# A four-layer graph network on one core: the 25 node tiles taken in another order

## What was changed

```diff
 CAPS = [41, 24, 22, 21, 20, 19, 19, 18, 18, 17, 17, 17, 16, 16, 15, 15, 14, 14, 14, 13, 13, 12, 11, 10, 9]
-RANKS = [*range(TILES - 2, 0, -2), *range(0, TILES, 2)]
+RANKS = [23, 22, 21, 20, 19, 18, 17, 16, 15, 13, 12, 11, 10, 9, 7, 6, 5, 4, 2, 1, 0, 3, 8, 14, 24]
 SLOTS = [CAPS[r] for r in RANKS]
```

## The program it belongs to

```python
edge_index = jnp.stack([src, dst])
h = jnp.maximum(_layernorm(x), 0.0)
x = x + L0(h, edge_index, ...)                  # softmax attention, 4 heads, then a batch norm
h = jnp.maximum(_layernorm(x), 0.0)
x = x + L1(h, edge_index, edge_attr_128, ...)   # segment_sum(x_comb[src], dst), two matrices
h = jnp.maximum(_layernorm(x), 0.0)
x = x + L2(h, src, dst, edge_attr_4, ...)       # two mesh convolutions, then attention, 8 heads
h = jnp.maximum(_layernorm(x), 0.0)
x = x + L3(h, edge_index, edge_attr_16, ...)    # segment_sum((x @ W)[src] * (edge_attr @ edge_w), dst)
```

## Where the time went without the edit

| | before |
|---|---|
| median of three runs | 3913.66 us (3909.62 to 3914.83) |
| the profiled execution, its own time | 3915.15 us |
| span of the profile | 3912.7 us |
| GpSimd (POOL) busy | 2590.2 us, 66% |
| VectorE (DVE) busy | 2216.7 us, 57% |
| TensorE (PE) busy | 1804.5 us, 46% |
| ScalarE (ACT) busy | 612.5 us, 16% |
| granted TensorE clock, mean | 0.684 of full speed |

### Its profile

How to read it: one execution, slowest core, us unless ns; L and a number is a source line. 1 busy time by engine, 2 the same in 40 slices (tenths; PEclk the granted TensorE clock), 3 DMA queues, 4 the chain that set the end, 5 groups by cost and what they waited for, 6 DMA issues and landing times. The chain is left out here.

```text
span 3912.7 us, 24218 instructions
## 1 busy us (share of the span) xinstructions
PE 1804.5 (46%) x6337; PEld 1034.9 (26%) x6338; DVE 2216.7 (57%) x4773; ACT 612.5 (16%) x1634; POOL 2590.2 (66%) x2732
## 2 busy tenths in 40 slices
PE   0234432443210011776676676676343345544553
PEld 0222221222100000443454343454222223221221
DVE  5657664666432233786797786797565678111111
ACT  0122221222100000232222222222000001000000
POOL 0277755774477776777773777773777674677776
PEclk9856655666555555788787887787566566676776
DMA  2133324333122322222221223221334432122321
GB/s 52 53 93 90 95 69 64 95 81 78 49 56 55 54 56 50 53 56 54 53 56 32 56 60 55 56 58 37 105 105 104 90 108 76 49 53 52 53 53 44
DMA packets 139466, 255.16 MB, mean 65 GB/s; under 512 B 51672, under 2 KB 83907, under 8 KB 139322
## 3 DMA queue, kind: packets, MB, share of 16 engines
q0 software_dynamic: 98960, 233.47, 25.0%
q1 hardware_dynamic: 40362, 20.09, 1.9%
HBM read 236.81 MB, written 16.55 MB: 65 GB/s over the span
## 5 line engine op out<-in xcount | busy, mean ns | idle before, releaser
L1284 POOL DMA_INDIRECT rows<-convolution_rows,sources x850 | 815.8, 960 | 325.7 <-issue 255.7
L154 POOL DMA_INDIRECT rows<-second_rows,sources x425 | 401.3, 944 | 205.8 <-issue 129.2
L154 POOL DMA_INDIRECT rows<-attention_rows,sources x425 | 402.9, 948 | 200.3 <-issue 128.6
L706 POOL DMA_INDIRECT rows<-first_rows,source_rows x425 | 402.3, 947 | 182.2 <-issue 128.0
L154 POOL DMA_INDIRECT rows<-last_rows,sources x425 | 401.3, 944 | 170.4 <-issue 129.2
L1757 DVE TENSOR_TENSOR rows<-rows,edge_weights 128x1024 f32<-128x1024 f32 (+6 forms) x65 | 66.7, 1027 | 444.1 <-DMA rows<-last_rows,sources 442.2
L1310 PE MATMUL node<-one_over_count,messages 128*128 128x128 f32 x1700 | 282.1, 344 | 52.0 <-ACT messages L1367 52.0
L1144 DVE TENSOR_REDUCE acc<-rows 128x128 f32<-128x1792 f32 (+15 forms) x25 | 94.8, 3792 | 359.9 <-DMA rows<-second_rows,sources 359.9
L1310 PEld LDWEIGHTS node<-one_over_count,messages 128*128 128x128 f32 x1700 | 278.3, 259 | 76.3 <-ACT messages L1367 69.8
L1297 PE MATMUL message<-conv_edge_w,meta_T 128*128 128x512 f32 (+3 forms) x468 | 255.5, 631 | 83.8 <-DVE messages L1428 77.1
L1728 PE MATMUL edge_weights<-L_edge_w,meta_T 128*128 128x512 f32 (+3 forms) x234 | 160.7, 826 | 244.3 <-DVE rows L1757 241.3
(11 more groups left out here) (374 smaller groups left out, 3753.0 us busy)
## 6 DMA issues: line engine op xcount, KB each, us to landing
rows<-convolution_rows,sources POOLq DMA_INDIRECT x850, 2.5
rows<-first_rows,source_rows POOLq DMA_INDIRECT x425, 2.6
rows<-second_rows,sources POOLq DMA_INDIRECT x425, 2.5
rows<-attention_rows,sources POOLq DMA_INDIRECT x425, 2.8
rows<-last_rows,sources POOLq DMA_INDIRECT x425, 2.5
convolution_rows<-new_rows SPq DMA_DIRECT2D x50, 64.0 KB, 1.6
attention_rows<-new_rows SPq DMA_DIRECT2D x25, 128.0 KB
own_projection<-x_by_degree SPq DMA_DIRECT2D x1, 1700.0 KB, 9.5
```

The lines of the kernel that those rows point to most:

```text
L154: nc.gpsimd.indirect_dma_start(out=G[:, at[t] + f - OFF[t], 0:width], out_offset=None, in_=table, in_offset=bass.IndirectOffsetOnAxis(ap=K ...
L706: nc.gpsimd.indirect_dma_start(out=G[:, at[t] + f - OFF[t], :], out_offset=None, in_=K.t0, in_offset=bass.IndirectOffsetOnAxis(ap=raw[:, f ...
L1284: nc.gpsimd.indirect_dma_start(out=G[:, uat[u] + k, :], out_offset=None, in_=K.tb[i], in_offset=bass.IndirectOffsetOnAxis(ap=K.idx[:, f0 + ...
```

## Expected

The prediction took GpSimd's issue to bound the six gathering stages, with the order moving only ring waits and VectorE's remaining work at stage ends. It summed 3913.7 + 22 + 4 + 10 = 3950 us, range 3927 to 3968 us.

## Measured

About level: a run takes 0.28% more time than it did.

| | before | after |
|---|---|---|
| median of nine runs | 3911.26 us (3907.3 to 3915.47) | 3921.93 us (3919.36 to 3925.66) |
| ratio | | 1.0028, 95% interval 1.0017 to 1.0038 |
| the profiled execution, its own time | 3915.15 us | 3921.61 us |
| span of the profile | 3912.7 us | 3917.6 us |
| POOL, DVE, PE busy | 2590.2, 2216.7, 1804.5 us | 2590.9, 2217.6, 1802.6 us |

What follows compares the result with a forecast made beforehand.

Steps and rivals of the forecast that it cites:

- The issue rate of GpSimd as the bound: Six gathering stages: GpSimd's issue binds at 1.25 us a slot, and the order leaves each stage's 425 slots unchanged.
- First attention layer, +22 us: First attention layer: three tiles in a row, not two, need the tile just before them; some comes back, +22 us.
- its strongest way to the other side: First-layer waits share one lag, the new one only shortening the next two, and tails gain: 3912 us; no difference 0.07.
- Attention of the third layer, +4 us: Third layer's attention: 21 slots instead of 22 before the wait, +1.25 us, plus waits in the flat rise; +4 us.
- Convolutions, +10 us: Two convolution passes: VectorE leaves the 41-slot tile late and only four tiles follow; +5 us each, +10 us.
- Sum and product passes, 0: Sum and product passes: rings of 96 and an idle VectorE, so no change, 0 us.

## Afterwards

### Why the prediction had the sign and missed the size

The forecast was +36 us in three terms, and the measured change is +10.7 us (3911.26 to 3921.93, ratio 1.0028, interval 1.0017 to 1.0038).

The main cause of the loss is the late place of the tile of 41 slots, and what it costs is VectorE's lag at the end of the two convolutions. There GpSimd has issued its last gather and stands until VectorE and TensorE are done. With this one tile moved back from place 20 to place 13 and the rest of the new order kept, the kernel took 3911.8 us, no different from before (ratio 1.0000, 0.9991 to 1.0009), and GpSimd's idle time at the two ends fell from 49.7 and 50.6 us to 42.9 and 42.8 us; the waits for a ring place in the third layer's attention took 6.6 us of that gain back. With this one tile moved late in the old order, to place 21, the ends grew from 48.4 and 49.9 us to 61.8 and 61.2 us, and the kernel took 3924.8 us (ratio 1.0038, 1.0025 to 1.0052), although the first layer ended 21.6 us earlier.

**The issue rate of GpSimd as the bound, which the order can't change.** This held. GpSimd is busy for 2590.9 us against 2590.2 us, and the change lies in its idle time alone.

**First attention layer, +22 us.** This step failed, and it makes most of the miss. The list of waits was right: the tiles of 24, 41 and 21 slots each waited for the ring place of the tile just before, where only two tiles had done so. The failing step was to add a new wait to the old ones, with only "some" coming back. The two waits of 28.0 and 25.3 us (53.3 us) became three of 16.3, 14.3 and 23.7 us (54.2 us), and the next gathering stage started 0.9 us later. While GpSimd stands at the new wait, VectorE goes on, and the source lookups of the large tile, which used to run into the next wait, are now done while GpSimd gathers. Two runs show that the wait by itself is nearly free: taken out of the changed kernel, the next wait grew from 14.3 to 26.7 us, the next stage began only 3.9 us earlier, and the kernel was no faster (ratio to before 1.0033, against 1.0028 with the wait); put into the kernel before, the next wait shrank from 28.0 to 12.9 us and the time rose by a ratio of 1.0008 (0.9998 to 1.0017). The prediction named this as its strongest way to the other side, and gave it too little weight.

**Attention of the third layer, +4 us.** The direction was right and the term too large. The wait behind the large tile grew from 18.5 to 21.5 us, with 21 slots in between instead of 22; the tiles of the flat rise waited 1.0 and 1.2 us, where a wait of 3.3 us went away. The waits of that stage for a ring place rose by 1.9 us (21.8 to 23.7 us), and the stage from its first gather to that of the next by 0.4 us (594.5 to 594.8 us).

**Convolutions, +10 us.** The mechanism was right: VectorE leaves the large tile late, and only tiles with many slots give it time to catch up. In the trace of before, VectorE took 17.7 us from the first message of a tile of 14 slots to that of the next tile, and 15.7 us for a tile of 11; the gathers at 1.27 us a slot take 17.7 and 13.9 us.

The size was near. In the two profiles the ends grew by 1.3 and 0.7 us only, and that comparison is unfair. In the profile of before, TensorE's sum of the 41 slots took 10.8 and 11.1 us in the two convolutions and VectorE waited for it; after the change it took 9.3 us in both, and VectorE didn't. Pairs with the same time of that sum can be had from two profiles with the old order and three with the new, which differ otherwise in the first layer alone. With the slow sum an end is 48.4 to 49.9 us in the old order and 52.5 to 53.9 us in the new; with the fast sum it is 45.9 us against 49.7 to 50.7 us. So the new order costs about 4 us at each end, some 8 us for both. This is an estimate from ten convolution passes. It is also a difference of two larger effects: with the tile of 41 slots at place 13, near its old place 12, the ends of the new order are 42.9 and 42.8 us, below those of the old order. The rest of the new order shortens the ends, and the late tile takes more than that back.

**Sum and product passes, 0.** This held within 1 us: `sum_pass` issued its gathers in 530.5 us before and 530.4 us after, the last pass in 530.6 and 530.5 us.

What stays open: the spans of the two profiles differ by 4.9 us, the medians by 10.7 us. By stage the 4.9 us are 0.9 us in the first layer, 0.2 in `sum_pass`, 1.1 and 1.3 in the convolutions, 0.4 in the third layer's attention and 1.0 in the last pass. The profiled execution of before, at 3915.15 us, is near the top of the range of nine others (3907.3 to 3915.47), and no profile of that kernel shows one from the bottom. The different time of TensorE's sum would account for most of the gap between the two figures, as it hides some 6 us of the 8 us at the ends; but these rest on few profiles.

### What to carry to other kernels

Waits of one engine on another that lies behind it are not terms of a sum: ask what the other engine does during a new wait, and take off what it would have done in the next one. A wait is worth money only if taking it away lets both engines run at once; here taking out one of three waits made the kernel no faster, and taking out all three, through 24 more places in a ring, made it 31 to 34 us faster. Where a pass ends with a barrier, put the largest tile early enough that tiles follow it in which the engine behind can catch up (here those of more than 14 slots); but look also at which tile needs its place in each ring, because both ends of that trade showed up here (convolution ends 14.6 us shorter, ring waits 6.6 us longer).

### What the runs showed of the hardware

The same instructions in the same order had different granted TensorE clocks from one kernel to another, and the difference went through to the end of the stage. Just behind the 41-slot tile of the first convolution, the changed kernel and the same with its new wait in the first layer taken out (a ring of 69 places there) show (stretch, us, busy of PE, PEld, DVE, ACT, POOL, granted clock, DMA share, GB/s), the first fence for the changed kernel:

```profile
2040.00:2070.00 30.00, 13.93 (x85) 10.63 (x86) 25.67 (x35) 8.26 (x8) 23.09 (x23) 0.72 0.20 51
```

and the second for the kernel with the wait taken out, where the stage began 4.0 us earlier, with the wait of VectorE that follows it. It has fewer matmuls in the stretch (58 instead of 85) because less of the sum of the 41 slots had run by its end:

```profile
2036.00:2066.00 30.00, 14.38 (x58) 9.78 (x57) 25.67 (x35) 8.25 (x8) 23.30 (x23) 0.60 0.18 51
```

```profile
2071.64 0.35 DVE L1466 SCALAR_TENSOR_TENSOR mean<-L_gnn_c_b,has_edges,node 128x128 f32<-128x128 f32 x1 [3.02 <-PE node L1318]
```

At 0.72 (more of the stretch at 2.4 GHz) VectorE didn't wait for the 41-slot sum; at 0.60 (nearer to 1.2 GHz) it waited 3.02 us, and GpSimd's idle time at the end of that convolution was 53.86 us instead of 49.65 us. TensorE's timeline has the sum itself, 82 matmuls, first for the changed kernel and then for the one with the wait taken out:

```profile
2061.84 9.32 PE L1310 MATMUL node<-one_over_count,messages 128*128 128x128 f32 x82
```

```profile
2059.20 11.26 PE L1311 MATMUL node<-one_over_count,messages 128*128 128x128 f32 x82
```

The granted clock was 1.00 from 2061.0 to 2071.2 us in the first and 0.81 from 2059.0 to 2070.5 us in the second. Ahead of it TensorE had stood idle in both, for 12.0 and 10.7 us and then for 4.6 us, the last time waiting for VectorE's next messages. The ten convolution passes of five profiles fall in two groups by the time of this sum:

| order, sum of the 41 slots | VectorE's wait for it | idle time of GpSimd at the end |
|---|---|---|
| old, 9.3 us (one pass) | none | 45.94 us |
| old, 10.8 to 11.1 us (three) | 2.4 to 2.6 us | 48.37, 49.90, 49.71 us |
| new, 9.3 us (three) | none | 49.65, 50.58, 50.70 us |
| new, 11.2 to 11.3 us (three) | 2.9 to 3.0 us | 53.86, 52.45, 52.91 us |

Behind the large tile VectorE never waits for rows again in these traces, so what is lost there is still missing at the end. The Trainium skill, "TensorE: Matmul & The Clock Gate", section "What's actually happening", says that the number of matmuls that one kernel runs on the slow clock varies from run to run; this fits what was seen here, 0.72 against 0.60 for the same work in two kernels. No kernel here was profiled twice; over the nine timed executions of the changed kernel the mean granted clock was 0.684 to 0.688.
